# Second product of a sorted mixture of experts: f32 against f16 halves, rows read from the bank in pairs

### What is the reference?

```python
def ffn(x, W_router, b_router, W1, b1, W2, b2):      # 8 experts, top 2, width 128 -> 512 -> 128
    flat_x = x.reshape(-1, D)
    logits = flat_x @ W_router + b_router
    top_vals, top_idx = jax.lax.top_k(logits, TOP_K)
    router_weights = softmax(sparse_logits)           # over the two chosen experts
    for e in range(NUM_EXPERTS):
        h = jax.nn.relu(flat_x @ W1[e] + b1[e])
        y = h @ W2[e] + b2[e]
        final_output += y * (router_weights[:, e] * mask_e)[:, None]

def attn(x, Wqkv, bqkv, Wout, bout):
    q, k, v = split(x @ Wqkv + bqkv)
    q, k = q / norm(q), k / norm(k)
    return (q * sum_over_t(k * v)) @ Wout + bout

x = x + 0.5 * ffn(layernorm(x), ...)
x = x + attn(layernorm(x), ...)
x = x + 0.5 * ffn(layernorm(x), ...)
```

### What does the change do?

For every unit but the first, `h_2` holds relu(h) as an f16 high half, written by ScalarE, and an f16 low half, computed by VectorE from the up bank and the high half. `w2_2` holds W2 times 16 in two f16 halves, converted once, between ticks 24 and 39, by ScalarE (high) and VectorE (low). The second product of these units has 12 f16 matmuls in place of 4 f32 products. Two tiles share one down bank, and one instruction reads 256 columns of it: VectorE for the first four pairs of a unit, with the bias, and ScalarE for the other four, the last of which is a single tile, where the bias comes from a matmul. Unit 0 keeps its f32 product, and is also read in pairs, all by VectorE. Constants, semaphores and buffers that only serve this are left out.

```diff
...
 EPS = 1e-5
 W1_SCALE = 16.0
 
-HALVED = 0.5 / W1_SCALE
+W2_SCALE = 16.0
+HALVED = 0.5 / (W1_SCALE * W2_SCALE)
 FAR = -3.0e38
 
 
...
     up_hi_at = {(0, 0): 6, (0, 1): 7, (0, 2): 7, (0, 3): 8, (1, 0): 9, (1, 1): 11, (1, 2): 12, (1, 3): 13}
     up_lo_at = {(0, 0): 9, (0, 1): 9, (0, 2): 9, (0, 3): 9, (1, 0): 10, (1, 1): 12, (1, 2): 13, (1, 3): 14}
     begin = {0: 10}
+    turn_w2 = {(c, half): 24 + 2 * (half * CH + c) for half in range(2) for c in range(CH)}
 
     sort_at = {j: begin[0] + 2 * j - (3 if j else 2) for j in range(E)}
     LOAD0 = 19
...
 
         xT = [sb(f"xT{i}", [P, 2, MAXT * P], F16) for i in range(3)]
         h_s = sb("h_s", [P, 3, FF])
+        h_2 = sb("h_2", [P, 3, 2, FF], F16)
+        w2_2 = [[sb(f"w2_2{h}{c}", [P, E * D], F16) for c in range(CH)] for h in range(2)]
         y_sb = [sb(f"y_sb{i}", [P, MAXT, D]) for i in range(2)]
         pairs = sb("pairs", [P, 8 * GROUP])
         part, kxv, v_sb, res_b = (pairs[:, 2 * k * GROUP:2 * (k + 1) * GROUP].rearrange("p (b t d) -> p b t d", b=2, t=TB)
...
         def stores(u):
             return (tiles[u] + 1) // 2
 
+        pair0 = [sum(stores(k) for k in range(u)) for u in range(U + 1)]
+
+        def pair_of(u, j):
+            return pair0[u] + j // 2
+
+        by_act = [u > 0 and k >= E // 2 for u in range(U) for k in range(stores(u))]
+
+        def out_count(p):
+
+            return sum(a == by_act[p] for a in by_act[:p + 1])
+
+        def wait_out(eng, p):
+            eng.wait_ge(e_ya if by_act[p] else e_yv, out_count(p))
+
 
         fold_ps = (up_ps[0], up_ps[1], up_ps[2], down_ps[0], down_ps[1], up_ps[2], down_ps[0], down_ps[1])
 
...
                     sp.dma_start_transpose(xT[u % 3][:, :, k * P:m * P], x_rows[u % ROOMS][k * P:m * P, :]).then_inc(x_ld[u % 3][c], 16)
 
             def store_rows(u, k, m):
-                sp.wait_ge(e_y, first[u] + m)
+                wait_out(sp, pair_of(u, k))
                 sp.dma_start(y_rows[u][k * P:m * P, :].rearrange("(j p) d -> p j d", p=P), y_sb[u % 2][:, k:m, :]).then_inc(y_st[u], 16)
 
             def load_attention():
...
             g.memset(pick2[0:1, :], W1_SCALE / 16.0).then_inc(consts, 1)
             pool.wait_ge(consts, 25)
             g.memset(pick2[32:33, :], W1_SCALE / 16.0).then_inc(consts, 1)
+            pool.wait_ge(consts, 26)
+            g.memset(pick16[:, :], 0.0).then_inc(consts, 1)
+            pool.wait_ge(consts, 27)
+            g.memset(pick16[0:1, :], W1_SCALE * W2_SCALE / 16.0).then_inc(consts, 1)
+            pool.wait_ge(consts, 28)
+            g.memset(pick16[32:33, :], W1_SCALE * W2_SCALE / 16.0).then_inc(consts, 1)
 
             for m in range(MAXM):
                 g.memset(digit[0:1, m:m + 1], float(E ** m)).then_inc(digits, 1)
...
                 act.wait_ge(e_up, q + 1)
                 if q >= 3:
                     act.wait_ge(e_down, q - 2)
-                s.activation(h_s[:, q % 3, :], up_ps[q % 3][:, :], ACT.Relu).then_inc(e_hi, 1)
+                s.activation(h_2[:, q % 3, 0, :] if u else h_s[:, q % 3, :], up_ps[q % 3][:, :], ACT.Relu).then_inc(e_hi, 1)
+
+            def weight_down_hi(c, half):
+                act.wait_ge(w2_in[half], 16 * CH)
+                n = slice(half * HALF * D, (half + 1) * HALF * D)
+                s.activation(w2_2[0][c][:, n], w2_s[c][:, n], ACT.Copy, scale=W2_SCALE).then_inc(w2_hi, 1)
+
+            def expert_out(u, j):
+                p = pair_of(u, j)
+                act.wait_ge(e_down, first[u] + j + 1)
+                if u >= 2:
+                    act.wait_ge(y_st[u - 2], 16 * stores(u - 2))
+                k = j - j % 2
+                s.activation(y_sb[u % 2][:, k:j + 1, :], down_ps[p % 2][:, 0:(j + 1 - k) * D].rearrange("p (j d) -> p j d", d=D), ACT.Copy).then_inc(e_ya, 1)
 
             def att_norm(b, t):
                 if t == 0:
...
                 if n == share1:
                     shares(1)
 
+                for c, half in due(n, turn_w2, 0):
+                    weight_down_hi(c, half)
                 if n - 1 in up_at:
                     hidden(*up_at[n - 1])
+                if n - 1 in down_at:
+                    u, j = down_at[n - 1]
+                    if (j % 2 or j == tiles[u] - 1) and by_act[pair_of(u, j)]:
+                        expert_out(u, j)
 
         @block.vector
         def _(dve):
...
 
             def expert_out(u, j):
                 q = first[u] + j
+                p = pair_of(u, j)
                 dve.wait_ge(e_down, q + 1)
-                if j == 0 and u >= 2:
+                k = j - j % 2
+                if k == 0 and u >= 2:
                     dve.wait_ge(y_st[u - 2], 16 * stores(u - 2))
-                if u == 1 and j == 0:
+                if u == 1 and k == 0:
                     dve.wait_ge(b2_rows, 16)
-                if u and j < E:
-                    v.scalar_tensor_tensor(out=y_sb[u % 2][:, j, :], in0=b2_all[:, j * D:(j + 1) * D], scalar=W1_SCALE,
-                                           in1=down_ps[q % 2][:, 0:D], op0=ALU.mult, op1=ALU.add).then_inc(e_y, 1)
+                rows = y_sb[u % 2][:, k:j + 1, :].rearrange("p j d -> p (j d)")
+                here = down_ps[p % 2][:, 0:(j + 1 - k) * D]
+                if u:
+                    v.scalar_tensor_tensor(out=rows, in0=b2_all[:, k * D:(j + 1) * D], scalar=W1_SCALE * W2_SCALE,
+                                           in1=here, op0=ALU.mult, op1=ALU.add).then_inc(e_yv, 1)
                 else:
-                    v.tensor_copy(y_sb[u % 2][:, j, :], down_ps[q % 2][:, 0:D]).then_inc(e_y, 1)
+                    v.tensor_scalar(rows, here, W2_SCALE, None, ALU.mult).then_inc(e_yv, 1)
+
+            def hidden_low(u, j):
+                q = first[u] + j
+                dve.wait_ge(e_hi, q + 1)
+                if q - 3 >= first[1]:
+                    dve.wait_ge(e_down, q - 2)
+                v.scalar_tensor_tensor(out=h_2[:, q % 3, 1, :], in0=up_ps[q % 3][:, :], scalar=0.0, in1=h_2[:, q % 3, 0, :],
+                                       op0=ALU.max, op1=ALU.subtract).then_inc(e_lo, 1)
+
+            def weight_down_lo(c, half):
+                dve.wait_ge(w2_hi, half * CH + c + 1)
+                n = slice(half * HALF * D, (half + 1) * HALF * D)
+                v.scalar_tensor_tensor(out=w2_2[1][c][:, n], in0=w2_s[c][:, n], scalar=W2_SCALE, in1=w2_2[0][c][:, n],
+                                       op0=ALU.mult, op1=ALU.subtract).then_inc(w2_lo, 1)
 
             def combine_first(l, b, h):
                 i = order(l, b)
...
             v.memset(b1_raw[:, :], 0.0).then_inc(bias_room, 1)
             v.memset(b2_raw[:, :], 0.0).then_inc(bias_room, 1)
             for n in range(TICKS):
+                if n - 2 in up_at and up_at[n - 2][0]:
+                    hidden_low(*up_at[n - 2])
                 for l, b in route_due(n, "stats"):
                     route_stats(l, b)
                 for l, b in route_due(n, "var"):
...
                         att_out(b, h)
 
                 if n - 1 in down_at:
-                    expert_out(*down_at[n - 1])
+                    u, j = down_at[n - 1]
+                    if (j % 2 or j == tiles[u] - 1) and not by_act[pair_of(u, j)]:
+                        expert_out(u, j)
+                for c, half in due(n, turn_w2, 1):
+                    weight_down_lo(c, half)
 
         @block.tensor
         def _(pe):
...
                     pe.wait_ge(b2_ok, 1)
                     pe.wait_ge(consts, 26)
 
-                if q < 2:
-                    pe.wait_ge(w1_lo, 7 + q)
-                else:
-                    pe.wait_ge(e_y, q - 1)
+                p = pair_of(u, j)
+                if j % 2 == 0:
+                    if p < 2:
+                        pe.wait_ge(w1_lo, 7 + p)
+                    else:
+                        wait_out(pe, p - 2)
                 pe.wait_ge(e_hi, q + 1)
                 e = expert(u, j)
-                o = down_ps[q % 2]
+                o = down_ps[p % 2][:, (j % 2) * D:(j % 2 + 1) * D]
+                if u == 0:
+                    for c in range(CH):
+                        mm(o, h_s[:, q % 3, c * P:(c + 1) * P], w2_s[c][:, bass.ds(e, D)], start=(c == 0), stop=False, skip_group_check=True)
+                    mm(o, pick2[:, :], b2_s[:, bass.ds(e, D)], start=False, stop=True, skip_group_check=True).then_inc(e_down, 1)
+                    return
+                if u == 1 and j == 0:
+                    pe.wait_ge(w2_lo, 2 * CH)
+                    pe.wait_ge(consts, 29)
                 for c in range(CH):
-                    r = mm(o[:, 0:D], h_s[:, q % 3, c * P:(c + 1) * P], w2_s[c][:, bass.ds(e, D)], start=(c == 0),
-                           stop=(u > 0 and j < E and c == CH - 1), skip_group_check=True)
-                if u and j < E:
-
-                    r.then_inc(e_down, 1)
-                    return
```

(18 more changed lines are left out.)

### Where does the old version spend its time?

One profiled execution on the slowest core, in us unless ns is written; L12 is line 12 of the kernel. 1 busy time (PEld: TensorE's weight loads), 2 busy tenths in 40 slices (PEclk: granted clock), 3 DMA queues, 4 the chain that ended last, 5 costly groups with the idle time before them and its releaser, 6 DMA issues.

```text
span 290.4 us, 8180 instructions
## 1 busy us (share of the span) xinstructions
PE 256.8 (88%) x2842; PEld 237.0 (82%) x2842; DVE 130.5 (45%) x603; ACT 131.3 (45%) x289; POOL 133.4 (46%) x165
## 2 busy tenths in 40 slices
PE   4699898899999999999999999999999999999000
PEld 4136898899978999799988999799999999999000
DVE  4658955546341279125762179224551141142420
ACT  4435663265457363654656353653653343332000
POOL 7365073556473540756146550755156530550550
PEclk9999999999999999999999999999999999999655
DMA  6995089842471227322292225422292384222220
GB/s 213 345 309 173 0 137 233 167 133 74 111 183 55 56 75 130 110 83 66 62 184 75 67 73 113 128 66 77 61 200 85 82 166 127 75 75 75 90 72 9
DMA packets 61787, 33.48 MB, mean 115 GB/s; under 512 B 33267, under 2 KB 57652, under 8 KB 61750
## 3 DMA queue, kind: packets, MB, share of 16 engines
q1 hardware_dynamic: 56454, 22.47, 32.1%
q0 software_dynamic: 4096, 8.40, 10.1%
q10 hardware_dynamic: 1200, 2.10, 2.2%
HBM read 10.54 MB, written 15.07 MB: 88 GB/s over the span
## 4 chain that ended last, share of the span: by engine, by line
PE 61%; DVE 11%; issue 8%; POOL 8%; DMA 6%; ACT 3%; POOLq 1%; SPq 0%; ACTq 0%
PE bank L1161 26%; PE bank L1140 6%; PE bank L1142 6%; PE bank L1141 6%; POOL back L528 5%; PE bank L1094 4%; DMA back<-y_rows,slot_i 3%; PE bank L1186 3%; DMA wqkv_top<-in_L_attn_Wqkv 3%; ACT w_raw L622 1%; PE bank L1067 1%; PE bank L1207 1%; PE bank L1201 1%; PE bank L1192 1%; PE bank L1199 1%
## 5 line engine op out<-in xcount | busy, mean ns | idle before, releaser
L1161 PE MATMUL bank<-w_s,h_s 128*128 128x128 f32 (+1 forms) x960 | 133.2, 282 | 2.7 <-DVE y_sb L874 2.6
L1161 PEld LDWEIGHTS bank<-w_s,h_s 128*128 128x128 f32 x960 | 116.9, 192 | 5.2 <-issue 4.6
L610 ACT ACTIVATE h_s<-bank 128x512 f32<-128x512 f32 x120 | 71.2, 593 | 77.9 <-PE bank L1142 74.2
L515 POOL DMA_INDIRECT x_rows<-x_s,slot_i x64 | 64.1, 1001 | 77.8 <-issue 69.5
L528 POOL DMA_INDIRECT back<-y_rows,slot_i x64 | 60.9, 952 | 68.0 <-issue 39.1
L1140 PE MATMUL bank<-xT,w_s 128*128 128x128 f16 x480 | 86.8, 219 | 0.1
L1142 PE MATMUL bank<-xT,w_s 128*128 128x128 f16 x480 | 86.8, 219 | 0.0
L1141 PE MATMUL bank<-xT,w_s 128*128 128x128 f16 x480 | 86.8, 219 | 0.0
L1140 PEld LDWEIGHTS bank<-xT,w_s 128*128 128x128 f16 (+1 forms) x480 | 47.8, 100 | 2.2 <-issue 1.2
L1141 PEld LDWEIGHTS bank<-xT,w_s 128*128 128x128 f16 (+1 forms) x480 | 46.9, 98 | 2.0 <-issue 1.3
L1142 PEld LDWEIGHTS bank<-xT,w_s 128*128 128x128 f16 (+1 forms) x480 | 46.9, 98 | 0.0
(11 more groups left out here) (126 smaller groups left out, 233.1 us busy)
## 6 DMA issues: line engine op xcount, KB each, us to landing
y_rows<-y_sb SPq DMA_DIRECT2D x56, 128.0 KB, 1.9
w_raw<-in_L_ffn_W ACTq DMA_DIRECT2D x2, 1024.0 KB, 7.5
w_s<-in_L_ffn_W SPq DMA_DIRECT2D x8, 256.0 KB, 5.3
x_rows<-nought SPq DMA_DIRECT2D x2, 960.0 KB, 8.6
res<-in_L_attn_x SPq DMA_DIRECT2D x4, 256.0 KB, 7.4
x_rows<-x_s,slot_i POOLq DMA_INDIRECT x64, 2.3
back<-y_rows,slot_i POOLq DMA_INDIRECT x64, 2.5
out<-res SPq DMA_DIRECT2D x3, 256.0 KB, 2.2
```

The lines of the kernel that those rows point to most:

```text
L515: g.indirect_dma_start(x_rows[u % ROOMS], bass.IndirectOffsetOnAxis(ap=slot_i[:, l, c, t:t + 1], axis=0), x_s[:, t, :, :].rearrange("p h d ...
L610: s.activation(h_s[:, q % 3, :], up_ps[q % 3][:, :], ACT.Relu).then_inc(e_hi, 1)
L1161: r = mm(o[:, 0:D], h_s[:, q % 3, c * P:(c + 1) * P], w2_s[c][:, bass.ds(e, D)], start=(c == 0), stop=(u > 0 and j < E and c == CH - 1), s ...
```

### How long did it take before?

| what | value |
|---|---|
| median of 3 runs (lowest to highest) | 290.7 us (289.03 to 291.08) |
| span of the profiled execution | 290.4 us |
| PE (TensorE) busy | 256.8 us, 88% |
| VectorE busy | 130.5 us, 45% |
| ScalarE busy | 131.3 us, 45% |
| GpSimd busy | 133.4 us, 46% |
| share of the chain that ended last: PE / VectorE / GpSimd / issue | 61% / 11% / 8% / 8% |
| of it, the second product (L1161) | 26% |

### What happened to the run time?

Run time went up by 6.6%.

The changed kernel takes 309.25 us (median of 6 runs, 306.72 to 309.88) against 290.27 us before (6 runs, 288.20 to 292.32): slower, ratio 1.0662, 95% interval 1.0622 to 1.0702. The profiled execution, the fastest of the six at 306.72 us, has a span of 304.9 us against 290.4.

What follows compares the result with a forecast made beforehand. The prediction took TensorE to bound the kernel, busy 39.28 of 40 us between 150 and 190 us. It summed 290.7 - 29 + 8 + 2 = 271.7, likeliest 271 us, 8 times in 10 between 263 and 282.

Steps and rivals of the forecast that it cites:

- The step that failed first: Second product on TensorE: 12 f16 matmuls take 0.67 us in place of 0.95, 0.28 us less a tile, 29 us over 105.
- The second: VectorE bursts between tiles: late low halves make TensorE wait 2 us on each of four units, 8 us in all.
- The low half: VectorE, each tile: one added 128x512 subtraction, like one that took 688 ns; VectorE goes from 0.29 to 0.8 us a tile.
- the tail behind the last tile: Gather, combine and store behind the last product: nothing counted off it.
- reading the rows in pairs: VectorE's 286 ns reading of a tile's rows: half given to ScalarE, the rest done two tiles at a time.
- The 2 us on converting W2 in unit 0: Converting of W2 during unit 0: 2 us added to the time.
- The rival of the prediction: All seven units: bursts and combines awaiting gathers delay low halves 5 us or more each, 35 us, giving 297; slower: 0.05.

### Why was the prediction wrong?

It said 271 us and the kernel took 309.25 us, against 290.27 before.

**Main cause.** Two costs outweighed the saving. One is VectorE's new instruction for the low half of h, 0.69 us a tile, which delays short steps of the next batch that TensorE waits for. With the low half left out and TensorE's 12 matmuls kept (the high half taken a third time), the kernel took 292.95 us, 16.3 us less than the changed one. The other is TensorE's own instruction stream: matmuls whose address stands in a register need address steps, and where both products of a tile have such addresses these steps set the pace. With constant experts in place of those in registers the kernel took 298.31 us, 10.9 us less. With both edits it took 269.5 to 280.4 us in four executions, all below the 290.27 us of the kernel before; with either cost left in, none of the saving was left.

**The step that failed first: "The change puts 12 f16 matmuls of the same shape there, which I take at the same 0.67 us. That removes 0.28 us a tile", 105 times.** It holds where at most one of two neighbouring products takes a register: 1.34 us from tile to tile in place of 1.62, or 1.40 in place of 1.67 with the bias matmul. It fails where both do, in 5 tiles of 15. The rate of 0.056 us was measured on a first product while it alternated with f32 instructions 0.12 us apart, and there the sequencer was ahead with its address steps, by 0.6 us in one tile and by 0.1 us three tiles later. Such a tile had 15 address steps mostly 0.11 us apart, an estimated 1.7 us, in a tile of 1.67 us; the new second product brings four more, since 8 of its 12 matmuls have an ALU_OP of 32 ns of their own. So the sequencer is the limit: in one tile the second product takes 1.36 us and the first rises from 0.67 to 0.95 us, and in units 6 and 7 these tiles went from 1.67 to between 2.0 and 2.4 us, while the other ten of a unit saved 0.27 us each. That cancels: units 6 and 7, almost nothing but tiles, took 47.7 us before and 47.0 after, and 39.6 us with constant experts. Of the 8.1 us that the term promised for them, 0.7 came. The Trainium skill, "Advanced Engine Details and Errata", Sequencer Loop, describes an engine's sequencer that queues engine instructions and executes control instructions itself; the trace agrees in that each address step is shown on the sequencer, 32 ns long and mostly 0.11 us after the one before it.

**The second: that a burst on VectorE would make the second product wait for its low half, 2 us in each of four units.** The profile with the change shows no such wait between 56 and 240 us; with constant experts it shows 2.6 us of it in all. VectorE's queue was the right place to look, the victim and the size were wrong. The routing and attention steps of the next batch pass from TensorE to ScalarE to VectorE and back within one or two ticks, and TensorE meets them between the tiles. With 0.69 us a tile in front of them, and shorter tiles behind, TensorE waited 10.9 us for the routing mask and 4.0 us at the attention's transposes, where before it had waited for the mask not at all in that stretch and 1.7 us at the transposes. Four of the waits for the mask took 2.4 to 2.5 us, and behind each of them TensorE ran at half clock for a while; a fifth such stretch came at 168.8 us, while it ran matmuls of one column behind a wait of 0.43 us. Between 56 and 232 us the granted clock averaged 0.95 in place of 1.00. Units 1 to 5 took 176.3 us in place of 158.0, and 161.3 us without the low half. That it is the length of the instruction and not its data was tried: with an instruction of the same length that nothing reads, the kernel took 314.49 us, and with only VectorE's wait for the relu in its place 294.12 us. Why the unread instruction costs 5 us more than the real one is open.

**What held.** The low half took 687 ns, where the like instruction of the kernel before took 688; nothing came off the tail behind the last tile (25.0 and 25.4 us). That reading the rows in pairs costs nothing was assumed, and alone with the f32 product it took 288.22 us against 290.26. The 2 us on converting W2 in unit 0 did not appear: unit 0 took 32.4 us with the converting and without it, against 34.8 us before, where the rows were not read in pairs.

**The rival of the prediction.** It named low halves held back by bursts and late gathers in all seven units and gave 297 us. It was right that VectorE's queue costs, but TensorE did not wait for the low halves, and the outcome was beyond it, because it did not know the address steps.

**Open.** With both costs away the kernel was still above the 256 to 266 us that had been expected of that run, by 3.5 us in its fastest execution and by 10 to 14 us in the others. In the profile of its slowest execution TensorE waited 15.7 us at the attention's transposes and VectorE 11.7 us for gathered rows; that the ticks have become too short for the gather is likely and was not tested. How much of the loss is the half clock and how much the waits before it was not separated either. An upper estimate from the average clock is 0.05 x 176 us, some 8 to 9 us.

### What carries over to other kernels?

Take a matmul's rate from a stretch in which the instructions around it are those of the changed kernel: a rate of register-addressed matmuls that is measured between slower ones hides the address work, and twelve short instructions with eight address steps can be slower than eight long ones with four. Count the address steps of a tile before: here 15 of them at 0.11 us already filled its 1.67 us. Before giving an idle engine more work in every tile, look for the short chains that pass through its queue within a tick or two and end at the engine that bounds; its busy share (45% here) says nothing about them. Where TensorE would stand for over 2 us, allow for half clock behind the wait.

### What did the runs show of the hardware?

- Address steps of TensorE's sequencer (most of them an ALU_OP of 32 ns) mostly start 0.11 us after each other, in the kernel before and in the changed one. Where they come faster than the matmuls need them, nothing is seen: a register-addressed f16 second product between constant first products took 0.72 us with its bias (256.87 to 257.59 us), 0.056 us from matmul to matmul. Where one such product follows the other, a matmul with an address step of its own starts about 0.11 us after the one before it, and the product takes 1.36 us.
- The limit works backwards too: the unchanged first product slowed from 0.67 to 0.95 us because the sequencer was no longer ahead.
- After 2.55 us without matmuls TensorE's granted clock stood at 0.50 from 186 to 189 us, full again by 189.5 us. In the kernel before it was 1.00 from 56 to 232 us. Not every such wait is followed by it: with constant experts, waits of 2.22 us (up to 122.97 us) and of 2.52 us (up to 225.66 us) left the clock at 1.00.
